# A LoRA FFN with a quantized second layer: the order of the first units, of the LoRA rows and of the x replacement

## What was changed

- PE's order at the head of a group was gate 0, A, A, up 0, LoRA of pair 0, gate 1; it is gate 0, up 0, A, A, gate 1, LoRA of pair 0.
- In a pair the LoRA rows of the gate followed the gate unit and those of the up followed the up unit; now both follow the up unit and signal `lora_done`, and a unit signals `unit_done` at its own end.
- In the first group the first B tile was read from the gathered copy in DRAM; now 24 small transfers bring it from the input directly, issued between and behind those of the A units. Unit 5 is loaded before the wait for the gathers, and all eight gathers are issued ahead of unit 4.
- At a group's end, x was replaced after the output tile was evacuated; now its sum for the residual is read one unit earlier, and x is replaced from then on.
- VectorE's and ScalarE's streams follow the new order; the codebook's preparation on VectorE goes behind the first four splits.

```diff
 
 
 
-U_G0, U_A, U_UP0, U_P = 0, 1, 3, 2
+U_G0, U_UP0, U_A, U_P = 0, 1, 2, 2
...
@@ -191,7 +193,7 @@
         def raw_by_tile(c, last):
 
             raw, at = w_raw[:, c % 2, :], c if last else c % U_FFN
-            if U_A <= at < U_UP0 or is_ad(at):
+            if U_A <= at < U_A + 2 or is_ad(at):
                 return raw.rearrange("p (c k) -> p k c", k=KT)
             return raw.rearrange("p (k c) -> p k c", k=KT)
 
...
@@ -259,19 +261,22 @@
             load_unit(U_G0, None, w_in[0, :, :])
             for part, loaded in zip(FIRST_PARTS, x_first_loaded):
                 sp.dma_start(x_staged[:, part, :], x_in[0, :, part, :]).then_inc(loaded, 16)
+            load_unit(U_UP0, None, w_in[1, :, :])
             wait(idx_ready, 1)
             first = [adapter(0, b) for b in range(BG)]
             for s in range(2):
                 c = U_A + s
                 raw = w_raw[:, c % 2, :].rearrange("p (m b n) -> p m b n", m=2, b=BG // 2)
+                wait(w_split, c - 1)
                 for b in range(BG // 2):
-                    if s == 1 and b == 0:
-                        wait(w_split, c - 1)
                     sp.dma_start(raw[:, :, b, :],
                                  agu_in[first[s * (BG // 2) + b], :, :, :].rearrange("a p m n -> (a p) m n")).then_inc(w_loaded[c % 2], 16)
+                for b in range(s * (BG // 2), (s + 1) * (BG // 2)):
+                    for c in range(3):
+                        rows = slice(32 * c + b % 2 * RANK, 32 * c + b % 2 * RANK + RANK)
+                        sp.dma_start(b_raw[rows, b // 2, :],
+                                     bgu_in[first[b], 0, :, :].rearrange("a r n -> (a r) n")).then_inc(b_loaded, 16)
             for b in range(BG):
-                if b == BG // 2:
-                    load_unit(U_UP0, 0, w_in[1, :, :])
                 gather_b(0, b // 4, b % 4, first[b])
 
             def b_source(g, n):
...
-                    else:
-                        load_unit(c, half, w_in[1, :, :])
 
                 unit(4)
+                unit(5)
 
                 wait(b_gathered, (g + 1) * (16 * BG))
-                unit(5)
                 with loop(sp, 2) as i:
                     for k in range(16):
                         if k % 4 == 0:
...
+                if not last:
+                    wait(b_gathered, (g + 2) * (16 * BG))
+                    load_b((g + 1) * LN_B, b_source(g + 1, 0), 2 * P)
...
             def round_b(n, width):
-                act.wait_ge(b_loaded, n * 48 + 48)
+                act.wait_ge(b_loaded, 16 * (3 * n + 3 + MORE_B))
...
-                done(0)
+                def paired(q):
+                    act.wait_ge(lora_done, g * FT + q + 1)
+
+                done(U_G0)
                 round_unit(4, half)
                 round_b(g * LN_B, 2 * P)
-                done(2)
+                done(U_UP0)
+                round_unit(5, half)
+                done(U_A + 1)
                 place_t(2 * g, P, 2, gu_dst)
-                round_unit(5, half)
                 round_unit(6, half)
-                done(3)
+                round_unit(7, half)
+                paired(0)
+                round_b(g * LN_B + 1, 2 * P)
                 silu_pair(g * FT, 0)
-                round_b(g * LN_B + 1, 2 * P)
                 round_act(g * FT, 0, act_hi[:, 0:1, :])
-                round_unit(7, half)
                 def pairs(i, at):
                     for k in range(8):
 
                         act.wait_ge(unit_done, base + i * 8 + (5 + k))
+                        round_unit(8 + at * 8 + k, half + (i - at) * 4)
                         if k % 2 == 1:
                             q = i * 4 + (1 + k // 2)
+                            paired(q)
                             silu_pair(g * FT + q, 1 + k // 2)
                             round_b(g * LN_B + q + 1, 2 * P)
                             round_act(g * FT + q, 1 + k // 2, act_hi[:, bass.ds(q, 1), :])
-                        round_unit(8 + at * 8 + k, half + (i - at) * 4)
                 with loop(act, 4) as i:
                     pairs(i, 0)
                 pairs(4, 4)
                 done(44)
+                round_unit(48, half)
...
                     for k in range(12):
+                        if k % 3 == 2:
+                            j = it * 4 + k // 3
+                            act.wait_ge(x_loaded[(k // 3) % 2], 16 * (g * 4 + it * 2 + (k // 3 // 2 + 1)))
+                            act.wait_ge(xsum_done, g * HT + (j + 1))
+                            copy(x_hi[:, slice(j, j + 1), :], x_raw[:, (k // 3) % 2:(k // 3) % 2 + 1, :]).then_inc(x_rounded, 1)
 
                         act.wait_ge(unit_done, base + it * 12 + (U_D + 1 + k))
                         if k % 3 == 0:
                             round_b(g * LN_B + it * 4 + (FT + k // 3), P)
-                        if k % 3 == 2:
-                            j = it * 4 + k // 3
-                            act.wait_ge(x_loaded[(k // 3) % 2], 16 * (g * 4 + it * 2 + (k // 3 // 2 + 1)))
-                            act.wait_ge(evac_done, g * HT + j + (1 + BUFFERS))
-                            copy(x_hi[:, slice(j, j + 1), :], x_raw[:, (k // 3) % 2:(k // 3) % 2 + 1, :]).then_inc(x_rounded, 1)
...
                 split_x(j, j, slice(j, j + 1), staged=True)
-            split_unit(1, 1)
+            for c in range(1, SLOTS):
...
-                done(0)
+                done(U_G0)
                 split_unit(4, base + 4)
                 split_b(g * LN_B, 2 * P)
-                done(2)
+                done(U_UP0)
+                split_unit(5, base + 5)
+                done(U_A + 1)
                 place_gu(g)
-                split_unit(5, base + 5)
                 split_unit(6, base + 6)
-                done(3)
+                split_unit(7, base + 7)
+                split_b(g * LN_B + 1, 2 * P)
                 product(g * FT, 0)
-                split_b(g * LN_B + 1, 2 * P)
                 split_act(g * FT, 0, slice(0, 1))
-                split_unit(7, base + 7)
...
                     for k in range(8):
-                        dve.wait_ge(unit_done, base + i * 8 + (5 + k))
+                        split_unit(8 + at * 8 + k, base + i * 8 + (8 + k))
                         if k % 2 == 1:
                             q = i * 4 + (1 + k // 2)
                             product(g * FT + q, 1 + k // 2)
                             split_b(g * LN_B + q + 1, 2 * P)
                             split_act(g * FT + q, 1 + k // 2, bass.ds(q, 1))
-                        split_unit(8 + at * 8 + k, base + i * 8 + (8 + k))
                         share(steps, k, 8)
...
@@ -930,13 +940,14 @@
                     for k in range(12):
                         j = it * 4 + k // 3
                         if k % 3 == 2:
-                            residual(g * HT + j, k // 3, slice(j, j + 1))
+                            split_x((g + 1) * KT + j, k // 3, slice(j, j + 1))
                         dve.wait_ge(unit_done, base + it * 12 + (U_D + 1 + k))
                         if k % 3 == 0:
                             split_b(g * LN_B + FT + j, P)
+                        if k % 3 == 1:
+                            residual(g * HT + j, k // 3, slice(j, j + 1))
                         if k % 3 == 2:
                             evacuate(g * HT + j, k // 3)
-                            split_x((g + 1) * KT + j, k // 3, slice(j, j + 1))
...
-            def pair(base, c, q, k, n_b):
+            def gate(base, c, q, k):
 
                 pe.wait_ge(w_split, base + c + 1)
 
                 pe.wait_ge(prod_done, q + 1)
-                unit(c % SLOTS, gate_ps[k % 2][:, :], x_moving)
+                unit(c % SLOTS, gate_ps[k % 2][:, :], x_moving).then_inc(unit_done, 1)
+
+            def up(base, c, k):
+                pe.wait_ge(w_split, base + c + 1)
+                unit(c % SLOTS, up_ps[k % 2][:, :], x_moving).then_inc(unit_done, 1)
+
+            def lora_pair(k, n_b):
                 pe.wait_ge(b_split, n_b + 2)
-                lora(gate_ps[k % 2], b_stack[:, :, 0:P], t_gu[:, 0, :, :]).then_inc(unit_done, 1)
-
-            def pair_up(base, c, k):
-                pe.wait_ge(w_split, base + c + 1)
-                unit(c % SLOTS, up_ps[k % 2][:, :], x_moving)
-                lora(up_ps[k % 2], b_stack[:, :, P:2 * P], t_gu[:, 1, :, :]).then_inc(unit_done, 1)
+                lora(gate_ps[k % 2], b_stack[:, :, 0:P], t_gu[:, 0, :, :])
+                lora(up_ps[k % 2], b_stack[:, :, P:2 * P], t_gu[:, 1, :, :]).then_inc(lora_done, 1)
...
+
+                up(base, U_UP0, 0)
...
-                pe.wait_ge(w_split, base + U_UP0 + 1)
-                unit(U_UP0 % SLOTS, up_ps[0][:, :], x_moving)
-                pe.wait_ge(b_split, g * LN_B + 2)
+                gate(base, 4, g * FT + 1, 1)
 
                 pe.wait_ge(t_hi_placed, 2 * g + 1)
                 pe.wait_ge(t_lo_placed, 2 * g + 1)
-                lora(gate_ps[0], b_stack[:, :, 0:P], t_gu[:, 0, :, :])
```

(55 more changed lines are left out.)

## The program it belongs to

```python
def lora_add(base, inp, A, B):
    t = einsum('bri,bni->bnr', A[0][idx], inp)
    return base + einsum('bor,bnr->bno', B[0][idx], t) * 0.5
gate = lora_add(x @ W_gate.T, x, A_gate, B_gate)
up   = lora_add(x @ W_up.T,   x, A_up,   B_up)
act  = silu(gate) * up
x    = x + lora_add(act @ W_down.T, act, A_down, B_down)
x    = x + x @ w_eff.T      # w_eff from weight, codebook, scales and a LoRA of rank 64
```

## Where the time went without the edit

| | |
|---|---|
| time, median of 3 runs | 1824.71 us (1824.71 to 1825.88) |
| profiled execution, its own time | 1823.87 us |
| its span | 1822.3 us |
| TensorE (PE) | 1784.6 us busy, 98%, 8400 matmuls |
| VectorE (DVE) | 1478.2 us busy, 81% |
| ScalarE (ACT) | 621.7 us busy, 34% |
| GpSimd (POOL) | 144.5 us busy, 8% |
| hi copy of a weight unit, ScalarE, mean | 1087 ns |
| lo subtract of a weight unit, VectorE, mean | 1244 ns |
| weight unit, issue to landing, median | 3.5 us |
| chain that ended last | PE 88%, DVE 5%, ACT 2%, issue 2%, DMA 2% |

### Profiler output for the unedited kernel

How to read it: one execution, slowest core, us unless ns; L and a number is a source line. 1 busy time by engine, 2 the same in 40 slices (tenths; PEclk the granted TensorE clock), 3 DMA queues, 4 the chain that set the end, 5 groups by cost and what they waited for, 6 DMA issues and landing times.

```text
span 1822.3 us, 28260 instructions
## 1 busy us (share of the span) xinstructions
PE 1784.6 (98%) x8400; PEld 1482.9 (81%) x8400; DVE 1478.2 (81%) x2883; ACT 621.7 (34%) x755; POOL 144.5 (8%) x268
## 2 busy tenths in 40 slices
PE   5999999999999999999999999999999999999998
PEld 4888888887888888887888888888888888888886
DVE  5888887987788887986888887987888887996553
ACT  4333334224333333224333343224333333222330
POOL 4000000010000000010000000010000000001100
PEclk8999999999999999999999999999999999999999
DMA  7555543554555544554555444555444445545552
GB/s 229 182 164 160 166 140 126 171 168 128 186 163 164 154 136 146 157 168 147 165 163 173 150 129 154 161 159 164 137 144 141 140 124 158 159 148 195 184 190 81
DMA packets 157052, 285.79 MB, mean 157 GB/s; under 512 B 16898, under 2 KB 97938, under 8 KB 156482
## 3 DMA queue, kind: packets, MB, share of 16 engines
q1 hardware_dynamic: 143906, 248.56, 43.7%
q0 software_dynamic: 13088, 36.70, 7.2%
HBM read 264.16 MB, written 44.11 MB: 169 GB/s over the span
## 4 chain that ended last, share of the span: by engine, by line
PE 88%; DVE 5%; ACT 2%; issue 2%; DMA 2%; SPq 0%; DVEq 0%; ACTq 0%; POOLq 0%; POOL 0%
PE out_ps L972 10%; PE out_ps L974 10%; PE out_ps L973 10%; PE gate_ps L972 9%; PE up_ps L972 8%; PE gate_ps L974 8%; PE gate_ps L973 8%; PE up_ps L974 8%; PE up_ps L973 8%; PE gate_ps L1002 2%; PE up_ps L1002 2%; PE t_ps L1085 2%; DVE room L774 1%; PE t_ps L1012 1%; ACT w_hi L511 1%
## 5 line engine op out<-in xcount | busy, mean ns | idle before, releaser
L511 ACT ACTIVATE w_hi<-w_raw 128x1024 fp32r<-128x1024 f32 x320 | 347.1, 1087 | 480.2 <-PE gate_ps L1002 214.3
L676 DVE TENSOR_TENSOR w_lo<-w_raw,w_hi 128x1024 fp32r<-128x1024 f32 x308 | 382.5, 1244 | 98.6 <-ACT w_hi L511 88.8
L774 DVE COPY_PREDICATED room<-q_mask,code_ps 128x256 f32<-128x256 uint8 (+1 forms) x840 | 362.6, 480 | 2.9
L972 PE MATMUL gate_ps<-x_hi,w_hi 128*128 128x512 f32 x704 | 283.9, 403 | 13.1 <-DVE x_lo L683 12.5
L974 PE MATMUL gate_ps<-x_hi,w_lo 128*128 128x512 f32 x704 | 277.8, 395 | 0.0
L973 PE MATMUL gate_ps<-x_lo,w_hi 128*128 128x512 f32 x704 | 276.4, 393 | 0.0
L768 DVE TENSOR_SCALAR q_mask<-room,thr 128x256 uint8<-128x256 f32 (+1 forms) x840 | 272.2, 365 | 0.7
L972 PE MATMUL up_ps<-x_hi,w_hi 128*128 128x512 f32 x672 | 268.3, 399 | 0.0
L972 PE MATMUL out_ps<-act_hi,w_hi 128*128 128x512 f32 x672 | 264.6, 394 | 0.2 <-DVE w_lo L676 0.2
L974 PE MATMUL up_ps<-x_hi,w_lo 128*128 128x512 f32 x672 | 262.7, 391 | 0.0
L974 PE MATMUL out_ps<-act_hi,w_lo 128*128 128x512 f32 x672 | 262.0, 390 | 0.0
(11 more groups left out here) (128 smaller groups left out, 2105.9 us busy)
## 6 DMA issues: line engine op xcount, KB each, us to landing
w_raw<-w_in SPq DMA_DIRECT2D x268, 512.0 KB, 3.5
b_raw<-bgu_gathered SPq DMA_DIRECT2D x264, 128.0 KB, 2.5
w_raw<-weff_scratch SPq DMA_DIRECT2D x32, 512.0 KB, 4.2
bgu_gathered<-bgu_in SPq DMA_DIRECT2D x32, 352.0 KB
x_scratch<-x POOLq DMA_DIRECT2D x32, 256.0 KB, 2.6
out<-x POOLq DMA_DIRECT2D x32, 256.0 KB, 2.5
ad_gathered<-ad_in SPq DMA_DIRECT2D x32, 192.0 KB
w_raw<-ad_gathered SPq DMA_DIRECT2D x12, 512.0 KB, 3.4
```

The costliest lines, as they stand in the source:

```text
L511: return nc.scalar.activation(dst, src, ACT.Copy)
L676: done = nc.vector.tensor_tensor(by_tile(w_lo, c % SLOTS), raw_by_tile(c, last), f32(by_tile(w_hi, c % SLOTS)), ALU.subtract)
L774: add(lambda: nc.vector.copy_predicated(target, q_mask[:, 2 * (i % 3) + chain, 0:width], code_of.to_broadcast([P, width])), after=0, befor ...
L972: mm(out_ap, w_hi_ap, m_hi, start=start, stop=False)
```

## Expected

The prediction took the matmuls to bound the kernel, with TensorE busy for 98% of the span. Its terms, -2.9 - 5.6 - 3.4 - 1 = -12.9 us, gave 1812 us, between 1807 and 1819.

## Measured

Change in run time: -0.49%.

The changed kernel takes 1815.85 us (median of 5 runs, 1815.07 to 1816.70) beside 1824.71 us before: a ratio of 0.9951, with a 95% interval of 0.9940 to 0.9963, so 8.9 us less (6.8 to 10.9). The profiled execution took 1816.45 us, with a span of 1814.6 us; PE was busy for 1776.1 us of it, 8.5 us less than before, with the same 8400 matmuls.

What follows compares the result with a forecast made beforehand.

Steps and rivals of the forecast that it cites:

- The waits for x: Head of each later group: PE's three waits for the last x tile go, as the sum is read one unit earlier; -2.9 us.
- T's wait: Head of two of the three later groups: PE's wait for T's placement, ahead of gate 1, goes too; -5.6 us.
- The lower clock behind that wait: Gate 1 behind the wait for T's placement, two groups: slow matmuls, LoRA included, return to pace; about 1.7 us each, -3.4 us.
- The start: Kernel start: early waits go, but unit 4 is issued late and gate 1 starts near 41.5 us; -1 us, between -5 and +4.
- In the steady pairs PE had no wait to lose, and none should come: Pairs behind the groups' heads: PE loses no wait there and gets no new one; no term in the sum.
- The matmuls stay the same: Whole kernel: the matmuls are unchanged, so only PE's idle time and slow stretches can be won; no term in the sum.

## Afterwards

### Why the prediction was right, and where its terms were off

The main cause of the gain is that PE no longer stands still, and no longer runs at the lower clock, at the head of the second and third group. Before, PE waited there 1.0 us for the last x tile and 2.8 us for T's placement, and then ran the first matmuls of gate 1 at half its pace. A quantization matmul stands once behind the head of each group, ahead of up 1, and marks it; from mark to mark these two stretches took 406.0 and 405.3 us, and after the change 400.2 and 400.0. That is 11.2 us; the fourth group's head, which had only the x wait, gave 0.8 us more, and the start of the kernel took 4.8 us back. The median fell by 8.9 us; the forecast was 12.7, within a range that holds the measured time. For the later groups 11.9 us were forecast and 12.0 measured, and that closeness is partly luck: a wait that was not foreseen took 3.5 us back in these three stretches (400.05 us each in the mean, and 398.88 in a version without it), and the x waits and the LoRA rows gave more than was counted.

- The waits for x, forecast -2.9 us: all three are gone, and the term was too small. With x replaced early as the only change the kernel took 6.0 us less (4.2 to 7.9). By the starts of the same matmuls, each of the three waits was worth 1.26 or 1.27 us and not 1.0, since the idle time in the rows counts from the end of the last matmul's record (431.77 + 0.39 in the second group), while these matmuls start 0.23 us apart: from start to start it is 433.14 - 431.77 = 1.37 us, 1.14 too many, and the first matmul behind the wait lost another 0.1. That makes 3.8 us, and a wait of 0.3 us for x in the second layer, which went too, belongs to the 0.7 us won behind the fourth mark. With x replaced late again in the changed kernel it took 6.2 us more (about 3.5 to 8.9), and T's wait came back (1.0 and 1.2 us), since VectorE reached the next group's splits later. So the two parts lean on each other: x early alone left T's waits at 5.4 us, and all the rest of the change without it left 2.2; the 5.6 us go only with both.
- T's wait, forecast -5.6 us: gone. The reason given was that VectorE's splits of the first units now lie beside up 0 and no longer between A and the mask of T. The traces bear it out. VectorE in the second group, first the mask in the kernel before, then in the changed kernel the last quantization step, the first split and the mask:

```profile
443.28 0.69 DVE L841 TENSOR_TENSOR t_masked<-t_ps,mask_gu 128x512 f32<-128x512 f32 x1
```

```profile
441.77 0.56 DVE L819 TENSOR_TENSOR room<-room 128x384 f32<-128x384 f32 x1
...
445.42 1.22 DVE L690 TENSOR_TENSOR w_lo<-w_raw,w_hi 128x1024 fp32r<-128x1024 f32 x1 [3.10 <-ACT w_hi L517]
...
449.48 0.69 DVE L853 TENSOR_TENSOR t_masked<-t_ps,mask_gu 128x512 f32<-128x512 f32 x1 [0.33 <-PE t_ps L985]
```

Before, PE ended T at 439.85 us and VectorE masked it 3.4 us later, behind the splits. Now PE ends T only at 449.44, as up 0 stands ahead of it, and VectorE, through with its splits, waits for it. VectorE still loses 3.1 us where its loop over the groups turns (442.33 to 445.42); the new order hides that. With the same loop written out in the kernel before, the 2.8 us lost there were gone, and so were T's waits of the second and third group. No run has the new order of the units by itself.
- The lower clock behind that wait, forecast -3.4 us: gone with the wait. With VectorE's loop written out in the kernel before, each of the two heads took 4.4 us less: 2.8 for the wait, as forecast, and 1.6 behind it, where 1.7 were forecast. (The forecast reckoned with 0.21 us, the mean over wide and narrow matmuls.) In the changed kernel gate 1's matmuls stand 0.23 apart in both groups. Where T's wait came back elsewhere, the same was seen: behind 2.46 us of waiting PE ran 12 matmuls at 0.43 us and not 0.23. The Trainium skill, in "TensorE: Matmul & The Clock Gate", section "What's actually happening", has two levels, 1.2 and 2.4 GHz, and says that an idle engine falls back to the lower; the trace agrees on the two paces, 0.43 and 0.23 us.
- The start, forecast -1 us between -5 and +4: it is +4.8, outside its own range, the term that was mis-sized. The small loads cost what was forecast (0.47 us each to issue, forecast 0.48). But unit 4 was forecast to be issued at about 34 us and to land 5 us later; it was issued at 36.33 and ScalarE took it up at 44.32, 8.0 us later, so that gate 1 started at 46.77 and not at 41.5. With the 24 small loads taken out gate 1 started at 39.35, 7.4 us earlier: they are a good part of the delay. But issuing units 4 and 5 ahead of the gathers, which brought gate 1 to 34.42, gained nothing in the time (0.9952 of before, against 0.9951): PE then waited 8.9 us for the next pair's B tile. With the wait for the gathers moved behind unit 6 as well, that unit was issued at 41.75, while the gathers were under way, and landed 8.7 us later, where the median of a unit's load in the changed kernel is 3.8. With the direct loads gone and five gathers issued from 11.82 us on, not 26.87, the LoRA rows of pair 0 came at 43.6 us and not at 54.6. So the start hangs on when the gathers end, not on one unit's place in SyncE's order. The Trainium skill, in "DMA: Bandwidth & Descriptors", section "Rules for kernel authors", says that transfers under 64 KB are mostly overhead; the trace agrees: 16 KB took 5.65 / 12 = 0.47 us to issue, where a unit of 512 KB took 0.36.
- "In the steady pairs PE had no wait to lose, and none should come": this step failed, in a small way. The changed streams of ScalarE and VectorE take the next unit's split ahead of the pair's product and B tile; behind the last pair that unit is an A_down unit with two split operations of 1.1 us, and the mixed unit's LoRA waited for its B tile, 3.3 us in four groups. With that B tile split first the waits are gone, and it is 398.9 us from mark to mark and not 400.0.
- "The matmuls stay the same": they do, but their neighbours don't. With the LoRA rows of both units together a plain pair takes 11.82 us and not 11.86, and a pair with a quantization matmul 12.69 and not 12.63; by these numbers 1 to 2 us in all that the forecast had not counted. As the only change it made the kernel 0.9992 of before (0.9982 to 1.0003), which agrees but does not show it by itself.

One thing stays open. Replacing x early as the only change took 6.0 us off in the medians, and the trace accounts for 4.5 of it; the interval, 4.2 to 7.9 us, does not tell whether there is more.

With what the runs taught, a version was built that issues five of the eight gathers in the 6 us in which SyncE waits for the second A unit's buffer, reads the first B tile from the gathered copy, loads units 4 and 5 early, prepares the codebook between the A units' splits, splits the mixed unit's B tile first and loads the later groups' first B tile ahead of their units. It takes 1805.28 us, 0.9890 of the kernel before (0.9875 to 0.9905), and beats both.

### What to carry to other kernels

A wait of one or two us of the engine that bounds the kernel is to be priced with what runs behind it: two waits of 2.4 us cost about 10 us together here, and even a wait of 1.0 us with no slow matmuls behind it cost 1.3. At a kernel's start, list what one queue issues in order, small loads at their issue price, and put the transfers that most later work hangs on into the time in which the queue would wait anyway. A reordering has to be followed to the end of each loop as well: here the last pair's successor was another kind of unit, and the wait came there.

### What was not expected of the hardware

- VectorE lost 2.8 us at each turn of its loop over the groups in the kernel before (the first from 437.97 to 440.78 us) and 3.1 and 3.2 in the changed one, and none where the same code was written out; the page names PE as what ended that wait, though the unit that VectorE needed was rounded by 436.57.
- The lower clock came after a wait as short as 1.19 us, but not after one of 1.03 us at the same place a group earlier. How long it lasts does not follow the wait: 2.7 us (six wide matmuls at 0.43 us) behind 1.19 us and behind 2.44 us, and 5 us (12 matmuls) behind 2.46 us.
- Where narrow matmuls stand next to other narrow ones PE loses less: a matmul of 256 columns between two wide units cost 12.69 - 11.82 = 0.87 us, and 12.63 - 11.86 = 0.77 next to LoRA rows.
